# A wait for landing at every fourth group of gathers, and fewer signals from TensorE, in a two-stage graph network

## The chip, the cores and the metric

The kernel runs on one core of a Trainium2 chip. The metric is the device time of one execution in microseconds; lower is better.

## The reference

A graph of 6250 nodes with 256 features and 106250 edges, sorted by destination: 100000 random ones and one loop at each node. Two networks are applied in turn, each to a normalised copy of `x`, and added to `x`. All numbers are float32.

```
# first network: 3 layers, 8 edge types
for l in range(3):
    xr = einsum('nd,rde->rne', x, W_rel[l])          # 8 x 6250 x 256
    agg = segment_sum(xr[edge_type, src], dst, 6250)
    x = relu(agg + x @ W_root[l] + bias[l])
# second network: attention over the incoming edges
h = x @ Wv + bv
e = (h @ wq + bq)[src] + (h @ wk + bk)[dst]
c = where(e > 0, e, 0.2 * e)
ex = exp(c - segment_max(c, dst)[dst])
attn = ex / segment_sum(ex, dst)[dst]
out = segment_sum(h[src] * attn[:, None], dst)
```

## The kernel before

The nodes are taken as 49 tiles of 128. Before each layer of the first network every tile is multiplied by the layer's 8 relation matrices (and its root matrix), and the 8 products of each node go to a table in HBM (`table`). A layer then needs, for each edge, one row of that table. The loops at the nodes are added apart, so that some 100000 edges are left; they stand in 787 chunks of 128 edges.

**Gathers.** GpSimd (POOL in the profile) fetches a chunk with one indirect DMA: 128 rows of 1 KB into one slot of `ring` in SBUF (line 674). Four chunks are a group (a "quad"), 197 groups make a pass, and there are four passes: one for each layer and one for the attention, where rows of `h_table` are fetched. The ring has room for 10 groups. Each place in it has a semaphore, `landed[n % 10]`, which the DMAs of group n raise by 16 each. From group 10 on POOL waits before a group until its place is free: in the layers by `quad_done`, which TensorE raises; in the attention by `released`, which the sync engine raises once the sums that read the old rows are done.

**TensorE in a layer.** For a tile of destinations, `sum_windows` waits for each quad's landing and adds its rows into 32-row windows of PSUM (`pair_ps`, line 1753). Two quads are a pair and fill one PSUM bank; there are 99 pairs, the last with one quad. `sum_tile` (line 1767, `both_sums`) then adds the windows up for the tile. Of the pairs that a tile needs newly, some two, the first half is summed before the turn of the last tile (`turn_sum`) and the rest after it. In the first two layers `transform` (line 1659) follows: the new features of the last tile times the next layer's matrices, in `NB` = 5 PSUM banks, 0 to 3 with two relations each and 4 with the root product. In the third layer it is `to_h`.

**Who waits for TensorE.** ScalarE copies finished pairs to SBUF (`keep_pairs`, line 1501) and banks 0 to 2 of a transform (line 1507). VectorE builds the masks for the windows, reusing two buffers (`mask_windows`, line 960), copies bank 3 (line 914), and adds the loops' products from the banks (line 939, bank q after its copy, tracked by `evacuated[q]`). Both wait for banks by counts of `transformed[b]`, 5 per transform. The sync engine stores the table from `stage`, for a layer's last tile bank by bank; the next pass's gathers wait until the whole table is stored.

Engines run their own instruction lists in order, as written; semaphores alone tie them together.

Of the kernel before, what the change touches and what calls it, by code (L numbers as in the profile page):

```python
# [20 lines left out]
def gnn_program(nc, x, src, dst, etype, w_rel, w_root, bias, wv, bv, wq, bq, wk, bk, out):  # L21
    N, D = x.shape
    E = src.shape[0]
    L, R = w_rel.shape[0], w_rel.shape[1]
    K = D // P
    NT = (N + P - 1) // P
# [3 lines left out]
    USES = [PAIRS + 1, PAIRS]  # L30
# [22 lines left out]
    GROUPS = -(-CH // GROUP)  # L53
    RINGS = 10
# [17 lines left out]
    BATCH = 16  # L72
    WINDOW = P // GROUP
    SPAN = 7
    PAIR = 2
    NP = -(-GROUPS // PAIR)
    SUM_RING = 4
# [40 lines left out]
    def gathers_to(l, n):  # L118
        of_ring = range(n % RINGS, GROUPS, RINGS)
        return sum(len(chunks_of(g)) * (l + (g <= n)) for g in of_ring)  # L120
# [13 lines left out]
    with ctx:  # L134
# [3 lines left out]
        def sem(name):  # L138
            return ctx.enter_context(nc.semaphore(name))
# [135 lines left out]
        NB = R // 2 + 1  # L275
# [54 lines left out]
        transformed = sems("transformed", 2)  # L330
# [2 lines left out]
        features_stored, features_loaded = sems("features_stored", 2), sems("features_loaded", 2)  # L333
        landed = sems("landed", RINGS)
        in_order = sem("in_order")
        quad_done, pair_kept = sem("quad_done"), sem("pair_kept")
        window_masked, tile_masked = sem("window_masked"), sem("tile_masked")
        row_step = sem("row_step")
        ROWS_SPREAD, REL_TURNED, REL_KEPT, ROWS_PLACED, ROWS_KNOWN = 3, 4, 6, 7, 8
# [138 lines left out]
        def _(pool):  # L478
# [185 lines left out]

            def gather_pass(l, table, width):
                if l:
                    pool.wait_ge(quad_done, l * GROUPS)
                for n in range(GROUPS):
                    if n >= RINGS and l < L:
                        pool.wait_ge(quad_done, l * GROUPS + n - RINGS + 1)  # L670
                    elif n >= RINGS:
                        pool.wait_ge(released, n - RINGS + 1)
                    for c in chunks_of(n):
                        pool.indirect_dma_start(  # L674
                            slot(c % RING, width), None, table,
                            bass.IndirectOffsetOnAxis(ap=code[:, c:c + 1], axis=0)).then_inc(landed[n % RINGS], 16)
# [203 lines left out]
        def _(dve):  # L880
# [72 lines left out]
            def mask_windows(l, first, end):  # L953
                for k in range(first, end):
                    chunks = range(CHUNKS_AT_ONCE * k, min(CHUNKS_AT_ONCE * (k + 1), CH))
                    if l or k > 1:
                        reused = l * GROUPS + (2 * PAIR * (k - 1) if k > 1 else 0)
                        dve.wait_ge(quad_done, reused)
                    shape = [P, len(chunks), WINDOW]
                    nc.vector.tensor_tensor(window_masks(k)[:, 0:len(chunks), :],  # L960
                                            rel_T[:, chunks[0]:chunks[-1] + 1].unsqueeze(2).to_broadcast(shape),
                                            node_row[:, 0:WINDOW].unsqueeze(1).to_broadcast(shape), ALU.is_equal
                                            ).then_inc(window_masked, 1)
# [275 lines left out]
            for l in range(L - 1):  # L1239
# [5 lines left out]
                for i in range(NT):  # L1245
                    j, b = divmod(i, 2)
# [10 lines left out]
            def sum_and_normalise(i, j, b, last=False):  # L1257
                dve.wait_ge(added, tile_added(L - 1, i))
                nc.vector.tensor_tensor(summed[:, :], sum_ps[b][:, 0:D], root[:, i, :], ALU.add  # L1259
                                        ).then_inc(summed_ready, 1)  # L1260
                dve.wait_ge(summed_ready, i + 1)
                dve.wait_ge(x_loaded[b], 16 * (j + 1))
                nc.vector.scalar_tensor_tensor(root[:, i, :], summed[:, :], 0.0, x_tile[:, b, :], ALU.max, ALU.add
                                               ).then_inc(residual_ready, 1)
                settle(dve, i + 1)
                dve.wait_ge(residual_ready, i + 1)
                statistics(root[:, i, :], NT + i)
                normalise(root[:, i, :], L * USES[b] + j, b)
                upcoming_masks(L - 1, i + 2)
                if last:  # L1270
                    dve.wait_ge(quad_done, L * GROUPS)
                    nc.vector.tensor_scalar(code[:, :], code[:, :], R.bit_length() - 1, None, ALU.arith_shift_right
                                            ).then_inc(code_shifted, 1)

# [166 lines left out]
        def _(act):  # L1441
# [51 lines left out]

            def keep_pairs(l, pairs):
                for p in pairs:
                    act.wait_ge(quad_done, l * GROUPS + min(PAIR * (p + 1), GROUPS))
                    if l or p >= SUM_RING:
                        act.wait_ge(added, tile_added(l, tiles_of_pair(p - SUM_RING) - 1) if p >= SUM_RING
                                    else tile_added(l, -1))
                    width = D * (min(PAIR * (p + 1), GROUPS) - PAIR * p)  # L1500
                    nc.scalar.copy(pair_sums(p)[:, 0:width], pair_ps[p % 2][:, 0:width]).then_inc(pair_kept, 1)  # L1501
# [13 lines left out]
            for l in range(L - 1):  # L1515
                conv_head(l)
                for i in range(NT + 1):
                    early, late = new_pairs(i) if i < NT else ((), ())
                    keep_pairs(l, early)
                    if i:  # L1520
                        j, b = divmod(i - 1, 2)
                        use = (l + 1) * USES[b] + j
# [7 lines left out]
            for i in range(NT + 1):  # L1530
# [4 lines left out]
                if i:  # L1535
                    j, b = divmod(i - 1, 2)
# [101 lines left out]
        def _(pe):  # L1638
# [5 lines left out]
                    last = nc.tensor.transpose(turn_ps[:, k, :], z[:, b, k * P:(k + 1) * P], ident[:, :])  # L1644
                last.then_inc(turned[b], 1)

            def transform(step, use, b, banks, first=False, lead=False, between=None):
                found = None
                if banks[0] == 0:
                    pe.wait_ge(xT_ready[b], use + 1)  # L1650
                for q in banks:
                    pe.wait_ge(evacuated[q], CREDIT + step)
                    if step == 0:
                        pe.wait_ge(first_weights[q], 16 * K)
                    if not first and q < R // 2 and not lead:
                        pe.wait_ge(root_step, loops_done(step - NT - 1, 2 * q + 2))
                    width = min(512, (R + 1) * D - 512 * q)
                    for k in range(K):
                        last = nc.tensor.matmul(bank[q][:, 0:width], xT[:, b, k, :],  # L1659
                                                weights[:, k, 512 * q:512 * q + width],  # L1660
                                                start=(k == 0), stop=(k == K - 1))
                    last.then_inc(transformed[b], 2 if first and q == NB - 2 else 1)
                    if q == 0 and between:
                        found = between()
                return found

            AHEAD = list(range(NB - 2))
            REST = list(range(NB - 2, NB))
            FIRST_REST = REST[:-1]
# [46 lines left out]
            for g in range(LOOPS // GROUP):  # L1716
                pe.wait_ge(node_masks_ready, 2 * GROUP * (g + 1))
                for k in range(GROUP):
                    last = nc.tensor.matmul(bank[NB - 1][:, 0:NT], node_masks[:, g % 2, k, :], tile_kinds[:, g % 2, k, :],
                                            start=(g == k == 0), stop=(g == LOOPS // GROUP - 1 and k == GROUP - 1))  # L1720
# [22 lines left out]
            def sum_windows(l, pairs):  # L1743
                for p in pairs:
                    if l or p > 1:
                        pe.wait_ge(pair_kept, l * NP + p - 1 if p > 1 else l * NP)
                    for q in range(PAIR * p, min(PAIR * (p + 1), GROUPS)):
                        k = GROUP * q // CHUNKS_AT_ONCE
                        pe.wait_ge(window_masked, l * MASK_BATCHES + k + 1)
                        pe.wait_ge(landed[q % RINGS], 16 * gathers_to(l, q))  # L1750
                        for c in chunks_of(q):
                            at_row = c % GROUP * WINDOW
                            last = nc.tensor.matmul(pair_ps[p % 2][at_row:at_row + WINDOW, q % PAIR * D:(q % PAIR + 1) * D],  # L1753
                                                    window_masks(k)[:, c % CHUNKS_AT_ONCE, :], slot(c % RING, D),
                                                    start=True, stop=True)
                        last.then_inc(quad_done, 1)

            def sum_tile(l, i, j, b):
                pe.wait_ge(tile_masked, l * NT + i + 1)
# [14 lines left out]
            for l in range(L - 1):  # L1774
                far_conv(l)
                pe.wait_ge(weights_loaded, weights_of(l + 1))
                for i in range(NT + 1):
                    early, late = new_pairs(i) if i < NT else ((), ())
                    sum_windows(l, early)
                    if i:  # L1780
                        j, b = divmod(i - 1, 2)
                        turn_sum(l, j, b)
                    sum_windows(l, late)
                    if i:
                        transform((l + 1) * NT + i - 1, (l + 1) * USES[b] + j, b, AHEAD + REST)
                    if i < NT:
                        sum_tile(l, i, i // 2, i % 2)

# [123 lines left out]
```

## Time and profile before

| | us |
|---|---|
| median of 3 runs (4534.32 to 4538.51) | 4536.65 |
| the profiled execution | 4541.31 |
| its span, first to last instruction | 4539.6 |
| POOL busy / TensorE busy in the span | 3133.2 / 3226.8 |
| first gather of the pass 0, 1, 2, 3 | 375.7, 1432.4, 2475.2, 3506.0 |
| last gather of pass 3 starts | 4504.15 |

Times in the trace count from the start of the span. POOL's busy time covers the writing of a gather's descriptors, not the transfer; the transfer is over when the semaphore of its group has its count. "Idle before" an instruction is the time that its engine did nothing just before it, with what ended that; "issue" means that nothing in the profile is seen to have ended it. The granted TensorE clock is 0.807 of full speed on average.

### The profile page before, as it was taken

How to read it: one execution, taken by the hardware profiler on the slowest of the kernel's cores; microseconds unless marked ns; L12 is line 12 of the kernel's file. 1: busy time of each engine (PE TensorE's matmuls, PEld its weight loads, DVE VectorE, ACT ScalarE, POOL GpSimd, SP SyncE). 2: the span in 40 equal slices, each digit the busy share in tenths (PEclk: the TensorE clock that was granted, in tenths of full speed). 3: DMA queues.
4: the chain of work that ended last, by engine and by line, in shares of the span. 5: the costliest groups of instructions: out<-in, count | busy, mean ns of one | idle time of the engine just before them, and what ended most of it. 6: DMA issues, size and time to landing. Idle time of an engine off the chain costs nothing.

```text
span 4539.6 us, 48781 instructions
## 1 busy us (share of the span) xinstructions
PE 3226.8 (71%) x14171; PEld 1954.6 (43%) x14171; DVE 1889.0 (42%) x4736; ACT 1221.0 (27%) x2949; POOL 3133.2 (69%) x3305
## 2 busy tenths in 40 slices
PE   9997877777785777777776454544454677777777
PEld 4444444444342343434333232322232566666666
DVE  4445555554553333333333222222222555555554
ACT  2231111111111111111111000000001576767676
POOL 2135777777774777777775777777775777777775
PEclk9997888888887888888888666666666788888888
DMA  6545666666664444444443344444443444444443
GB/s 214 188 180 193 210 211 203 218 201 209 212 212 142 149 155 153 158 150 158 150 150 129 113 116 117 115 117 115 115 116 97 116 118 118 118 119 120 120 118 87
DMA packets 239996, 680.98 MB, mean 150 GB/s; under 512 B 60188, under 2 KB 111988, under 8 KB 215028
## 3 DMA queue, kind: packets, MB, share of 16 engines
q0 software_dynamic: 152400, 419.03, 32.2%
q1 hardware_dynamic: 73256, 245.85, 14.6%
q10 hardware_dynamic: 14076, 12.93, 1.0%
q8 instruction: 124, 2.03, 0.2%
q14 instruction: 140, 1.15, 0.1%
HBM read 501.99 MB, written 175.58 MB: 149 GB/s over the span
## 4 chain that ended last, share of the span: by engine, by line
POOL 44%; PE 27%; issue 17%; DMA 5%; ACT 4%; DVE 3%; ACTq 0%; DVEq 0%; POOLq 0%; SPq 0%
POOL ring L674 44%; PE bank L1659 10%; PE both_sums L1767 5%; PE pair_ps L1864 4%; DMA ring<-table,code 4%; ACT masks L1565 2%; PE pair_ps L1753 2%; PE bank L1814 2%; PE bank L1796 2%; PE bank L1820 2%; ACT wide L1542 1%; DVE chunk_max L1382 1%; DVE wide L1306 1%; ACT stage L1581 0%; PE turn_root L1644 0%
## 5 line engine op out<-in xcount | busy, mean ns | idle before, releaser
L674 POOL DMA_INDIRECT ring<-table,code x2361 | 2307.6, 977 | 842.5 <-issue 742.0
L1659 PE MATMUL bank<-wide,xT 128*128 128x512 f32 x2352 | 1189.5, 663 | 3.6 <-ACT xT L1445 3.6
L1753 PE MATMUL pair_ps<-ring,masks 128*32 128x256 f32 x4722 | 447.0, 471 | 1022.2 <-DMA ring<-table,code 997.8
L674 POOL DMA_INDIRECT ring<-h_table,code x787 | 749.4, 952 | 274.4 <-issue 256.4
L1659 PEld LDWEIGHTS bank<-wide,xT 128*128 128x128 f32 x2352 | 491.0, 215 | 652.4 <-issue 646.2
L1501 ACT COPY masks<-pair_ps 128x512 f32<-128x512 f32 x297 | 173.1, 583 | 1847.4 <-PE pair_ps L1753 1847.4
L1753 PEld LDWEIGHTS pair_ps<-ring,masks 128*32 128x32 f32 x4722 | 121.7, 119 | 1238.1 <-issue 1153.7
L1767 PE MATMUL both_sums<-masks 128*128 128x256 f32 x2058 | 540.7, 421 | 1.6 <-ACT masks L1501 1.6
L1864 PE MATMUL pair_ps<-ring,stage 128*128 x1764 | 508.6, 437 | 41.9 <-ACT stage L1581 41.8
L1767 PEld LDWEIGHTS both_sums<-masks 128*128 128x128 f32 x2058 | 449.3, 218 | 83.4 <-issue 3.3
L1864 PEld LDWEIGHTS pair_ps<-ring,stage 128*128 128x128 f32 x1764 | 370.4, 222 | 104.1 <-issue 52.6
L939 DVE SCALAR_TENSOR_TENSOR root<-bank,loops,root 128x256 f32<-128x256 f32 x686 | 331.0, 483 | 168.3 <-ACT stage L1507 125.4
L939 DVE SCALAR_TENSOR_TENSOR root<-bank,loops,bias_row 128x256 f32<-128x256 f32 x98 | 47.4, 484 | 746.6 <-ACT stage L1507 746.4
L1371 DVE TENSOR_SCALAR masks<-masks,ring 128x128 f32<-128x128 f32 x882 | 195.4, 306 | 307.2 <-SPq L803 234.8
L1259 DVE TENSOR_TENSOR stage<-both_sums,root 128x256 f32<-128x256 f32 x49 | 20.8, 425 | 709.7 <-PE both_sums L1767 709.7
L1507 ACT COPY stage<-bank 128x512 f32<-128x512 f32 x294 | 172.0, 585 | 495.8 <-PE bank L1659 495.8
L1565 ACT ACTIVATE masks<-node_row,local 128x128 f32<-128x128 f32 x931 | 282.6, 397 | 0.0
L1820 PE MATMUL bank<-ident,wide 128*128 128x128 f32 x931 | 166.2, 306 | 124.4 <-ACT wide L1575 124.4
L1814 PE MATMUL bank<-ident,masks 128*128 128x128 f32 x931 | 185.0, 333 | 87.5 <-issue 57.8
L1542 ACT ACTIVATE wide<-bank,low_key 128x512 f32<-128x512 f32 (+1 forms) x245 | 162.7, 664 | 281.3 <-PE bank L1814 281.3
L1306 DVE SCALAR_TENSOR_TENSOR wide<-bank,key,wide 128x512 f32<-128x512 f32 (+1 forms) x245 | 176.3, 720 | 135.2 <-ACT wide L1542 135.0
L1814 PEld LDWEIGHTS bank<-ident,masks 128*128 128x128 f32 x931 | 145.5, 175 | 129.9 <-issue 111.7
(247 smaller groups left out, 2643.7 us busy)
## 6 DMA issues: line engine op xcount, KB each, us to landing
table<-stage SPq DMA_DIRECT2D x144, 1024.0 KB
back<-table SPq DMA_DIRECT2D x49, 1024.0 KB
ring<-table,code POOLq DMA_INDIRECT x2361
ring<-h_table,code POOLq DMA_INDIRECT x787
h_table<-stage SPq DMA_DIRECT2D x49, 130.0 KB, 2.6
back<-h_table ACTq DMA_DIRECT2D x49, 130.0 KB, 2.2
features<-xT SPq DMA_DIRECT2D x49, 128.0 KB, 4.0
first_T<-features SPq DMA_DIRECT2D x49, 128.0 KB, 3.6
```

Of the source, the lines that this page charges most:

```text
L674: pool.indirect_dma_start(slot(c % RING, width), None, table, bass.IndirectOffsetOnAxis(ap=code[:, c:c + 1], axis=0)).then_inc(landed[n % ...
L939: nc.vector.scalar_tensor_tensor(root[:, i, :], bank[t // 2][:, t % 2 * D:(t % 2 + 1) * D], loop_weight(i, t), root[:, i, :] if t else bia ...
L1306: return nc.vector.scalar_tensor_tensor(part, score_ps[c % 2][:, 0:part.shape[1]], key[:, bass.ds(i, 1)], part, ALU.add, ALU.max)
L1371: last = nc.vector.tensor_scalar(masks[:, b, s, :], masks[:, b, s, :], -FAR, source, ALU.mult, ALU.add)
L1542: return nc.scalar.activation(part, score_ps[c % 2][:, 0:part.shape[1]], ACT.Identity, scale=SLOPE, bias=low_key[:, bass.ds(i, 1)])
L1565: last = nc.scalar.activation(masks[:, b, s, :], node_row[:, :], ACT.Abs, scale=-1.0, bias=local[:, bass.ds(i, 1), s])
L1659: last = nc.tensor.matmul(bank[q][:, 0:width], xT[:, b, k, :], weights[:, k, 512 * q:512 * q + width], start=(k == 0), stop=(k == K - 1))
L1753: last = nc.tensor.matmul(pair_ps[p % 2][at_row:at_row + WINDOW, q % PAIR * D:(q % PAIR + 1) * D], window_masks(k)[:, c % CHUNKS_AT_ONCE, ...
L1767: last = nc.tensor.matmul(sum_ps[b][:, 0:D], masks[:, b, s, :], quad_sums(first_quad(i) + s), start=(s == 0 and l > 0), stop=(s == SPAN - 1))
L1814: last = nc.tensor.transpose(score_ps[c % 2][:, s % GROUP * P:(s % GROUP + 1) * P], masks[:, b, s, :], ident[:, :])
L1820: last = nc.tensor.transpose(attn_ps[c % 2][:, s % GROUP * P:(s % GROUP + 1) * P], scores[b][:, s * P:(s + 1) * P], ident[:, :])
L1864: last = nc.tensor.matmul(pair_ps[b][:, 0:D], attn_slot(s), at_offset(where[0][s]) if s < SLOTS else own_rows[:, b, 0:D], start=(s == 0), ...
```

## The change

POOL gets one more wait. With `DRAIN` = 4, before groups 4, 8, 12, ..., 196 of each pass it waits until all DMAs of the group before have landed. TensorE signals `pair_done` once for each pair, where it signalled `quad_done` for each quad, and all who waited for quads wait for pairs. In the transforms between layers (`by_part`) it signals after bank 1 (raising `transformed` by 2) and after bank 4 (by 3), where it signalled each bank; the sum is 5 as before. Nothing is computed otherwise.

```diff
+    DRAIN = 4
...
                 if l:
-                    pool.wait_ge(quad_done, l * GROUPS)
+                    pool.wait_ge(pair_done, l * NP)
                 for n in range(GROUPS):
+                    if n and n % DRAIN == 0:
+                        pool.wait_ge(landed[(n - 1) % RINGS], 16 * gathers_to(l, n - 1))
                     if n >= RINGS and l < L:
-                        pool.wait_ge(quad_done, l * GROUPS + n - RINGS + 1)
+                        pool.wait_ge(pair_done, l * NP + (n - RINGS) // PAIR + 1)
...
-                        reused = l * GROUPS + (2 * PAIR * (k - 1) if k > 1 else 0)
-                        dve.wait_ge(quad_done, reused)
+                        reused = l * NP + (2 * (k - 1) if k > 1 else 0)
+                        dve.wait_ge(pair_done, reused)
...
-                    act.wait_ge(quad_done, l * GROUPS + min(PAIR * (p + 1), GROUPS))
+                    act.wait_ge(pair_done, l * NP + p + 1)
...
-                    last.then_inc(transformed[b], 2 if first and q == NB - 2 else 1)
+                    if not by_part:
+                        last.then_inc(transformed[b], 2 if first and q == NB - 2 else 1)
+                    elif q in PARTS_END:
+                        last.then_inc(transformed[b], PARTS_END[q])
...
+            PARTS_END = {1: 2, NB - 1: NB - 2}
...
-                        last.then_inc(quad_done, 1)
+                    last.then_inc(pair_done, 1)
...
-                        transform((l + 1) * NT + i - 1, (l + 1) * USES[b] + j, b, AHEAD + REST)
+                        transform((l + 1) * NT + i - 1, (l + 1) * USES[b] + j, b, AHEAD + REST, by_part=True)
```

No instruction changes its place; what changes are the waits. On POOL at the start of pass 0 there stood (rows are instructions of the program in order, x3 means three alike, each DMA a gather, the ring's first 40 slots ahead of any wait):

```order
L674 DMA ring<-table,code 128x256 x40
L674 DMA ring<-table,code 128x256 [waits quad_done]
L674 DMA ring<-table,code 128x256 x3
L674 DMA ring<-table,code 128x256 [waits quad_done]
L674 DMA ring<-table,code 128x256 x3
L674 DMA ring<-table,code 128x256 [waits quad_done]
```

and with the change, at the same place (line 677 there is the gather), there stand:

```order
L677 DMA ring<-table,code 128x256 x16
L677 DMA ring<-table,code 128x256 [waits landed3]
L677 DMA ring<-table,code 128x256 x15
L677 DMA ring<-table,code 128x256 [waits landed7]
L677 DMA ring<-table,code 128x256 x7
L677 DMA ring<-table,code 128x256 [waits pair_done]
L677 DMA ring<-table,code 128x256 x3
L677 DMA ring<-table,code 128x256 [waits pair_done]
L677 DMA ring<-table,code 128x256 x3
L677 DMA ring<-table,code 128x256 [waits pair_done,landed1]
```

Every 16 gathers the first gather of a group now waits for the landing of the group that POOL issued just before it, from group 12 on beside its wait for a free place.

## Rows read from the trace of the kernel before

**Rows 1.** The page: the chain that ended last, shares by engine.
```profile
POOL 44%; PE 27%; issue 17%; DMA 5%; ACT 4%; DVE 3%; ACTq 0%; DVEq 0%; POOLq 0%; SPq 0%
```
**Rows 2.** Windows, line 674 alone, pass 0 and 3: length, POOL busy, clock, DMA.
```profile
375.70:1389.50 1013.80, 774.33 (x787) 0.85 0.63 209
...
3506.00:4505.20 999.20, 749.44 (x787) 0.82 0.44 118
sum 4025.20, POOL 3057.08; mean POOL 764.27
```
**Rows 3.** Groups by line, POOL: busy, mean ns | idle before, what ended it.
```profile
L674 POOL DMA_INDIRECT ring<-table,code x2361 | 2307.6, 977 | 842.5 <-issue 742.0 <-DMA table<-stage 81.4 <-PE pair_ps L1753 19.2
L674 POOL DMA_INDIRECT ring<-h_table,code x787 | 749.4, 952 | 274.4 <-issue 256.4 <-SPq L814 17.9
```
**Rows 4.** Timeline, POOL, pass 1: start, length, engine, line; idle before.
```profile
2009.48 0.95 POOL L674 DMA_INDIRECT ring<-table,code  x1 [0.30 <-issue]
2010.73 1.46 POOL L674 DMA_INDIRECT ring<-table,code  x1 [0.30 <-issue]
```
**Rows 5.** Waits, TensorE and POOL, whole span: us in total, times, longest.
```profile
PE pair_ps L1753 <- DMA ring<-table,code: 997.8, 308, 10.6
...
POOL ring L674 <- PE pair_ps L1753: 19.2, 63, 0.3
POOL ring L674 <- SPq L814: 17.9, 25, 1.2
```
**Rows 6.** Chain, pass 2: start, length, what (a DMA from its issue's start).
```profile
3159.29 2.77 DMA ring<-table,code
3162.06 0.14 issue
```
**Rows 7.** Windows, end of pass 2: length, PE, PEld, DVE, ACT, POOL, clock, DMA share, GB/s.
```profile
3483.20:3483.50 0.30, 0.30 (x2) 0.21 (x2) 0.00 (x0) 0.00 (x0) 0.00 (x0) 0.50 0.20 55
3483.50:3484.00 0.50, 0.50 (x3) 0.41 (x2) 0.00 (x0) 0.00 (x0) 0.00 (x0) 0.50 0.03 8
3484.00:3485.00 1.00, 1.00 (x3) 0.75 (x3) 0.00 (x0) 0.00 (x0) 0.00 (x0) 0.50 0.00 0
```
**Rows 8.** Timeline: last gather of pass 2; pass 3, gathers and the VectorE reads behind.
```profile
3480.44 0.95 POOL L674 DMA_INDIRECT ring<-table,code  x1 [0.30 <-issue]
...
4175.32 0.94 POOL L674 DMA_INDIRECT ring<-h_table,code  x1 [0.30 <-issue]
...
4178.40 0.87 DVE L1371 TENSOR_SCALAR masks<-masks,ring 128x128 f32<-128x128 f32 x4 [1.78 <-SPq L803]
...
4504.15 1.04 POOL L674 DMA_INDIRECT ring<-h_table,code  x1 [0.30 <-issue]
...
4508.36 0.87 DVE L1371 TENSOR_SCALAR masks<-masks,ring 128x128 f32<-128x128 f32 x4 [2.14 <-SPq L803]
```
**Rows 9.** Chain, end of pass 0: the landing of group 195.
```profile
1384.06 7.16 DMA ring<-table,code
```
**Rows 10.** Timeline, the last transform before pass 1, its last steps.
```profile
1426.48 0.58 ACT L1507 COPY stage<-bank 128x512 f32<-128x512 f32 x1 [1.13 <-PE bank L1659]
1427.16 1.07 DVE L939 SCALAR_TENSOR_TENSOR root<-bank,loops,root 128x256 f32<-128x256 f32 x2 [0.65 <-ACT stage L1507]
1428.00 1.03 PE L1659 MATMUL turn_root<-wide,xT 128*128 128x256 f32 x4
1428.20 0.69 DVE L914 COPY stage<-bank 128x512 f32<-128x512 f32 x1
```
**Rows 11.** Chain, from that transform to the first gather of pass 1.
```profile
1428.92 2.32 DMA table<-stage
...
1431.31 1.10 issue
```
**Rows 12.** Timeline, POOL, the first gathers of pass 3.
```profile
3506.02 0.94 POOL L674 DMA_INDIRECT ring<-h_table,code  x1 [24.63 <-issue]
3507.26 0.95 POOL L674 DMA_INDIRECT ring<-h_table,code  x1 [0.30 <-issue]
```

More of the change, by code:

```diff
@@ L335, in gnn_program @@
         in_order = sem("in_order")
-        quad_done, pair_kept = sem("quad_done"), sem("pair_kept")
+        pair_done, pair_kept = sem("pair_done"), sem("pair_kept")
         window_masked, tile_masked = sem("window_masked"), sem("tile_masked")
@@ L1270, in sum_and_normalise @@
                 if last:
-                    dve.wait_ge(quad_done, L * GROUPS)
+                    dve.wait_ge(pair_done, L * NP)
                     nc.vector.tensor_scalar(code[:, :], code[:, :], R.bit_length() - 1, None, ALU.arith_shift_right
@@ L1645, in turn, with transform @@
                 last.then_inc(turned[b], 1)
-            def transform(step, use, b, banks, first=False, lead=False, between=None):
+            def transform(step, use, b, banks, first=False, lead=False, between=None, by_part=False):
                 found = None
```

## The prediction

> **What bounds the kernel now.** I read the page first: POOL holds 44% of the chain that ended last, against 27% for TensorE, and a further 17% is "issue", time in which an engine waited for nothing that the profile shows [rows 1]. The second view is the busy time in the four passes. Each issues 787 gathers in 999 to 1014 us, and POOL is busy for only 749 to 774 us of each [rows 2]. The third is the list of POOL's groups, which says where the rest goes: 842.5 us of idle time before the 2361 table gathers, 742.0 of it "issue", and 256.4 of 274.4 before the others [rows 3]. So POOL hardly waits for anybody. The timeline shows it as a clock: 0.94 us of descriptor work, 0.30 us of gap, the next gather 1.25 us after the last, with now and then a gather of 1.0 to 1.5 us [rows 4]. 787 times 1.25 is 984 us, and the four passes together are 4025 us of the 4540.
>
> Everybody else follows. TensorE waits 997.8 us for landings of table gathers, 308 times [rows 5]; it works at POOL's heels. So a microsecond in which POOL issues nothing in a pass is a microsecond at the end, unless the pass has slack on POOL. Little is seen: its waits for releases of ring slots are 19.2 us in 63 cases, none over 0.3 us, which is the usual gap, and 17.9 us in 25 cases, all in the attention pass (pass 3) [rows 5].
>
> **The change part by part.**
>
> The drain. At groups 4, 8, ..., 196 of 197 POOL waits until the group that it has just issued has landed: 49 waits in a pass, 196 in all. Behind the waiting gather stand all later gathers of the pass, and behind these TensorE. The price of one is landing time, counted from the start of the last gather, plus the time from the landing to the next start, less the 1.25 us after which the next gather would have started anyway.
>
> Landing with a follower: in a quiet stretch the chain gives 2.77 us from the start of a group's last gather to its landing [rows 6]. But a drained gather has no follower. The trace has that case only at the end of each pass. The last gather of pass 2, the third, starts at 3480.44; DMA engines still work at 3483.20 to 3483.50 (share 0.20) and 3483.50 to 3484.00 (0.03), and from 3484.00 on nothing runs [rows 7, 8]. That is 3.1 to 3.6 us, though no other queue disturbs it. Pass 3 confirms it one relay further on: VectorE reads a group 3.08 us after its last gather started when POOL goes on behind it (4175.32 to 4178.40, group 131), and 4.21 us after when nothing comes behind (4504.15 to 4508.36) [rows 8]. So landing without a follower costs 0.8 to 1.1 us more than 2.77; I take 3.6, the bounds are 2.77 and 3.9.
>
> From landing to POOL's next start no row shows it alone. TensorE needs 0.14 us after a landing [rows 6], POOL needed 1.10 us where a branch stood between [rows 11], and its gap between two gathers is 0.30 us [rows 4]. The wait stands on the gather itself, with no branch, so I take 0.25, near the gap. One drain: 3.6 + 0.25 - 1.25 = 2.6 us. Times 196: 510 us.
>
> What lies under it. In pass 3 POOL has the 17.9 us of waits; 25 usual gaps of 0.30 in them are no waits, so 10 us go: a slower POOL will not have to wait for a release. In pass 0, the first, landings are later where a table store and the load of a block of table rows run together; counted from the pass's first gather, the drained groups come into this stretch in its last quarter (the last one, 1384.06, lands after 7.16 us instead of 2.77) [rows 9]. That is some 13 drains; at the most 13 x (7.16 - 3.6) = 46 us, at the least nothing, since the longer period moves gathers away from these transfers. I take 15.
>
> TensorE's signals. A signal once in a pair instead of once in a quad takes nothing from the path: ScalarE copies a whole pair before and after, VectorE's masks wait for an even number of quads, and ring slots, freed in pairs, are freed far ahead (no wait over 0.3 us, [rows 5]). Worth nothing; its cover is the ring's ten groups.
>
> Two signals in a transform. Banks 0 and 1 become known after bank 1, banks 2 to 4 only at the end. Inside a pass this makes ScalarE's and VectorE's copies and the table stores late by 2 to 3 us a tile; TensorE's waits for landings hide it, which are on average 3.2 us each now [rows 5] and grow with the drain. At the end of passes 0 and 1 it is on the path: transform, VectorE's copy of bank 3, store (2.32 us), next pass [rows 11]. Now bank 3 is copied at 1428.20, just after its matmuls, since the adds of banks 0 to 2 are already done [rows 10]. After the change ScalarE's copy of bank 2 (0.58) starts at the transform's end, near 1429.05, two adds from it follow (1.07), and only then bank 3's copy: 1430.8, which is 2.6 us later. Twice: 5 us.
>
> Sum: 510 + 15 - 10 + 5 = 520 us. The profiled execution took 4541.31 us, 1.7 more than its span and 4.7 more than the median of the runs. 4541.3 + 520 = 5061 in a profile; as a median of runs **5057 us**.
>
> **The rivals.**
>
> *Landing stays as it is.* If the 3.1 to 3.6 us at the pass ends belong to the end and not to the missing follower, a drain costs 2.77 + 0.25 - 1.25 = 1.77, or 1.66 with TensorE's 0.14: 325 to 347 us. With the same small terms (15 - 10 + 5) and the 4.7 us to the median that is 4870 to 4895 us. For it: drained groups have POOL's queue empty behind them, so nothing competes. Here a page speaks against me: the Trainium skill, "DMA: Bandwidth & Descriptors", section "Latency and other measured facts", says that the fixed cost of a DMA is mostly the memory's answer and becomes smaller under lighter load. By that rule landing would be at most 2.77 and this rival would be right. The two pass ends [rows 7, 8] show the opposite sign. Chance 0.14.
>
> *Worse than that.* The drained landings of pass 0 are disturbed throughout (46 instead of 15), landing is 3.9 and the restart 0.30, and the release loop of pass 3, which now has a drain in it, is again the slower one. 2.95 x 196 = 578, + 46 + 5 and 20 for the loop: 649, or 5185 us; with half of that excess over the forecast 5120. Chance 0.10.
>
> *Not slower: gathers become cheaper after a drain.* POOL's 0.94 + 0.30 us could contain a wait for room in its descriptor queue, which a drain would empty. It decides when the 16 gathers between two drains each become cheaper by 2.6 / 16 = 0.16 us, that is from 1.25 to 1.09; at 1.05 the time would be 4541 + 520 - 630 = 4430. Against it: pass 3 starts on an empty queue after 24.63 us of idling, and its gathers take 0.94 and 0.95 us at a gap of 0.30 from the first on [rows 12]. Chance 0.02.
>
> *The wait costs nothing.* It would have to be fulfilled when POOL comes to it, 1.25 us after the last gather started. The shortest landing in the rows is 2.77 [rows 6]. Then only the 5 us of the pass ends are left: 4542. Chance 0.02.
>
> **How the numbers follow.** The forecast (one drain at 2.0 to 2.85 us, 4940 to 5105) has 0.72, the rivals 0.14, 0.10, 0.02 and 0.02. The range 4880 to 5125 leaves out the last two, half of the first rival and half of the second, together 0.16. Faster by over 0.2% (about what a measurement of this kernel can tell from no change) has 0.02, within 0.2% 0.02, slower 0.96.
>
> **What would show it.** Right: POOL's group of table gathers keeps its mean of some 975 ns, and a new releaser appears in front of it, the landing of gathers, 196 times with some 2.9 us of idle time each (2.6 and the usual 0.30). Passes 0 to 3 grow by some 142, 127, 127 and 117 us, TensorE's waits for landings grow, the stretch before the first gather stays at 376 us, and the gaps behind passes 0 and 1 grow by 2 to 3 us. Wrong: idle times of 2.0 us (first rival), gathers well under 0.94 us (the third), or a pass that grows by more or less than its drains, which would mean that something other than POOL sets the pace in it. The weakest term is the landing without a follower, read from two pass ends: 0.1 us off is 20 us.

## The result and the profile after

The changed kernel takes **4900.89 us** (median of 8 runs, 4892.65 to 4906.28) against 4538.14 (8 runs): a ratio of 1.0801, 95% interval 1.0789 to 1.0813. That is 363 us more, where I had forecast 520; 4901 lies inside the range and 156 us under the point. It lies also under the stretch that I had called the forecast (4940 to 5105); the range holds it because it takes in half of the first rival.

The profiled execution has a span of 4896.6 us, 357.0 more than before. Its chain that ended last, by engine, to be held against [rows 1]:

```profile
POOL 56%; issue 19%; DMA 12%; PE 11%; DVE 1%; ACT 0%; POOLq 0%; DVEq 0%; SPq 0%; ACTq 0%
```

TensorE's share has fallen from 27 to 11%, POOL's and DMA's have grown: the chain now runs along POOL and, at each wait for a landing (a drain), through the landing. POOL's groups by line (busy, mean ns | idle before, what ended it) answer to [rows 3]:

```profile
L677 POOL DMA_INDIRECT ring<-table,code x2361 | 2309.0, 978 | 1123.0 <-issue 708.9 <-DMA ring<-table,code 325.3 <-DMA table<-stage 83.5
L677 POOL DMA_INDIRECT ring<-h_table,code x787 | 747.4, 950 | 355.3 <-issue 246.8 <-DMA ring<-h_table,code 108.2 <-SPq L817 0.3
```

A gather costs what it cost (978 and 950 ns against 977 and 952). New is the releaser "DMA ring<-table,code". The waits, TensorE and POOL, whole span (us in total, times, longest), give the counts:

```profile
PE pair_ps L1760 <- DMA ring<-table,code: 1208.2, 317, 13.0
...
POOL ring L677 <- DMA ring<-table,code: 325.3, 147, 4.1
POOL ring L677 <- DMA ring<-h_table,code: 108.2, 49, 3.2
```

There are 147 + 49 = 196 waits of 433.5 / 196 = 2.21 us. I had said 2.9 for the forecast and 2.0 for the first rival. Without the 0.30 us that stand before every gather, 374.7 us are lost in them, 1.91 us in each. The passes, as windows of the gather's line (length, POOL busy, clock, DMA share, GB/s), beside [rows 2]:

```profile
376.60:1503.00 1126.40, 778.78 (x787) 0.81 0.57 188
1542.10:2632.40 1090.30, 763.34 (x787) 0.79 0.44 142
2671.90:3764.20 1092.30, 766.80 (x787) 0.65 0.37 107
3786.90:4866.90 1080.00, 747.32 (x787) 0.84 0.40 110
sum 4389.00, POOL 3056.25; mean POOL 764.06
```

4389.0 against 4025.2: 363.8 us more, in the passes 112.6, 84.4, 86.0 and 80.8. POOL's busy time, summed over the passes, is the same to a microsecond. One drain in the quiet of pass 2, in POOL's timeline:

```profile
3001.62 0.95 POOL L677 DMA_INDIRECT ring<-table,code  x1 [0.30 <-issue]
3002.87 0.95 POOL L677 DMA_INDIRECT ring<-table,code  x1 [0.30 <-issue]
3005.87 0.95 POOL L677 DMA_INDIRECT ring<-table,code  x1 [2.05 <-DMA ring<-table,code]
3007.12 0.95 POOL L677 DMA_INDIRECT ring<-table,code  x1 [0.30 <-issue]
```

and the same place in the chain (start, length, what):

```profile
3002.87 2.74 DMA ring<-table,code
```

The last gather before the wait starts at 3002.87, its group has landed 2.74 us later, at 3005.61, and POOL starts again 0.26 us after that. So in a quiet stretch a drained landing takes 2.74 us, as good as the same as with a follower (2.77, [rows 6]), not the 3.6 that I had put in. The price is 2.74 + 0.26 - 1.25 = 1.75 us. Over all 196 waits the landing is 2.90 us on the mean (2.21 - 0.26 + 0.95), since some land late: the last 13 of pass 0 after 3.7 to 4.8 us, and some in pass 3.

At the end of pass 0 the chain has VectorE's copy of bank 3 behind ScalarE's copy of bank 2 and an add, as forecast (beside [rows 9 to 11]):

```profile
1495.00 4.26 DMA ring<-table,code
...
1535.70 0.88 PE turn_root L1662 x4
...
1536.60 0.59 ACT stage L1510
...
1537.27 0.49 DVE root L942
...
1538.26 0.69 DVE stage L917
...
1538.97 2.32 DMA table<-stage
```

The matmuls end at 1536.57 and the copy starts 1.69 us later; before, it started at the end of its own bank.

### The profile page after: what moved, and what is told of

Its sections match the earlier page's. It is cut to its first block, busy times and chain, and to the rows that moved or that the text cites. A ratio compares the mean times of both kernels' runs of the same rounds, so it can differ in the third digit from the quotient of the medians.

```text
span 4896.6 us, 48969 instructions
## 1 busy us (share of the span) xinstructions
PE 3280.9 (67%) x14171; PEld 1951.2 (40%) x14171; DVE 1870.8 (38%) x4736; ACT 1223.7 (25%) x2949; POOL 3132.4 (64%) x3305
## 4 chain that ended last, share of the span: by engine, by line
POOL 56%; issue 19%; DMA 12%; PE 11%; DVE 1%; ACT 0%; POOLq 0%; DVEq 0%; SPq 0%; ACTq 0%
POOL ring L677 56%; DMA ring<-table,code 9%; PE bank L1662 9%; DMA ring<-h_table,code 3%; PE both_sums L1774 1%; PE pair_ps L1760 0%; PE turn_root L1647 0%; PE turn_root L1662 0%; PE pair_ps L1871 0%; DVE stage L917 0%; DMA table<-stage 0%; PE both_sums L1771 0%; PE bank L1803 0%; DVE z L908 0%; DVE stats L897 0%
## 5 line engine op out<-in xcount | busy, mean ns | idle before, releaser
L1760 PE MATMUL pair_ps<-ring,masks 128*32 128x256 f32 x4722 | 473.3, 495 | 1227.8 <-DMA ring<-table,code 1208.2
L1662 PE MATMUL bank<-wide,xT 128*128 128x512 f32 x2352 | 1227.0, 681 | 3.3 <-ACT xT L1448 3.3
L1662 PEld LDWEIGHTS bank<-wide,xT 128*128 128x128 f32 x2352 | 505.9, 222 | 679.8 <-issue 674.4
L1871 PE MATMUL pair_ps<-ring,stage 128*128 x1764 | 497.2, 430 | 1.0 <-ACT stage L1584 0.9
L1821 PE MATMUL bank<-ident,masks 128*128 128x128 f32 x931 | 173.9, 316 | 203.2 <-DVE wide L1309 138.1
L1821 PEld LDWEIGHTS bank<-ident,masks 128*128 128x128 f32 x931 | 127.9, 163 | 259.0 <-issue 246.1
L952 DVE SCALAR_TENSOR_TENSOR root<-back,loops,root 128x256 f32<-128x256 f32 x392 | 192.7, 492 | 12.2
```

Of the source, the lines that this page charges most:

```text
L952: nc.vector.scalar_tensor_tensor(root[:, i, :], back[:, b, t * D:(t + 1) * D], loop_weight(i, t), root[:, i, :], ALU.mult, ALU.add).then_i ...
L1821: last = nc.tensor.transpose(score_ps[c % 2][:, s % GROUP * P:(s % GROUP + 1) * P], masks[:, b, s, :], ident[:, :])
L1871: last = nc.tensor.matmul(pair_ps[b][:, 0:D], attn_slot(s), at_offset(where[0][s]) if s < SLOTS else own_rows[:, b, 0:D], start=(s == 0), ...
```

## The experiments

### Which part of the change costs it

The wait alone, with TensorE's signals as before (`drain_only`):

```diff
+    DRAIN = 4
...
                 for n in range(GROUPS):
+                    if n and n % DRAIN == 0:
+                        pool.wait_ge(landed[(n - 1) % RINGS], 16 * gathers_to(l, n - 1))
```

> The kernel before with the wait at every fourth group alone; all signals as they were. Theory A (the wait on POOL is the whole change in time, each one costs the landing, 2.75 us, plus 0.26 less 1.25): within 10 us of the changed kernel, 4890 to 4905, with 49 waits in each pass. Theory B (a part of the 363 us comes from the two signals in a transform, which delay the table stores): at least 20 us under the changed kernel.

Measured: 4887.41 us (4882.23 to 4889.2), ratio 1.0768 [1.0752, 1.0785]: 349.6 us of the 363. POOL's waits for landings are those of the changed kernel, 433.8 us:

```profile
POOL ring L677 <- DMA ring<-table,code: 325.9, 147, 4.6
POOL ring L677 <- DMA ring<-h_table,code: 107.9, 49, 3.1
```

The complement (`signals_only`) is the change without the two lines that wait.

> The changed kernel without the wait: signals once in a pair and twice in a transform. Theory A: 3 to 6 us above the kernel before, all of it between passes 0 and 1 and between passes 1 and 2 (2 to 3 us each), no pass longer. Theory B: 20 us or more above it, and passes 0 and 1 longer, as late stores meet the gathers.

Measured: 4547.14 us against 4537.78, ratio 1.0022 [1.0013, 1.0031]: 9 us, more than I had given it. So this was taken apart. `parts_only` has the two signals of a transform alone (from its edit):

```diff
...
-                    last.then_inc(transformed[b], 2 if first and q == NB - 2 else 1)
+                    if not by_part:
+                        last.then_inc(transformed[b], 2 if first and q == NB - 2 else 1)
+                    elif q in PARTS_END:
+                        last.then_inc(transformed[b], PARTS_END[q])
...
```

> Of the change only the two signals in a transform: transformed is raised after bank 1 and after bank 4, quads are still signalled one by one, no wait on POOL. My prediction: 2.6 us at the end of pass 0 and of pass 1, nothing elsewhere: +5 us, 4543. From the run with both signal edits (gaps behind passes 0 and 1 grew by 1.0 and 4.5 us in its profile): 4543 to 4544. If it carries all that both signal edits cost: 4547. Rival: it is nothing, 4538, and the pairs cost it all.

Measured: 4543.95 us against 4538.54, ratio 1.0013 [1.0004, 1.0022]: 5.4 us. `pairs_only` has the signal for pairs of quads alone, with all who wait for it (from its edit):

```diff
...
-                        last.then_inc(quad_done, 1)
+                    last.then_inc(pair_done, 1)
...
```

> Of the change only the signal once for each pair of quads; transforms still signal bank by bank, no wait on POOL. My prediction: nothing, 4538 us. Rival: releases of ring places, known later by one quad, or masks that wait for a pair, hold somebody up: the 3 to 4 us that the two signals of a transform leave unexplained of the 9, 4542.

Measured: 4538.41 us, ratio 1.0000 [0.9991, 1.0009]: nothing that 4 us could show. The two together make 5.3 of the 9.4 us that they cost in one kernel; with intervals of 4 us either way this difference is not settled.

Where the 5.4 us lie is seen in the chain of `parts_only` before pass 2, from the last landing of pass 1 on (start, length, what):

```profile
2452.83 7.13 PE bank L1659 x16
2459.96 0.88 PE turn_root L1659 x4
2460.86 0.59 ACT stage L1507
...
2464.66 0.42 DVE z L1233
...
2466.04 7.13 PE bank L1659 x16
2473.17 0.88 PE turn_root L1659 x4
2474.07 0.59 ACT stage L1507
...
2475.73 0.69 DVE stage L914
```

The bank copy starts 9.69 us after the first matmul of the last transform (2466.04 to 2475.73); in the kernel before the chain has it 7.17 us after (2464.08 to 2471.25): the 2.5 us that I had worked out. But the transform before it is on this chain too: ScalarE's copy, VectorE's adds and the normalising of the next tile (`z`) stand between the two, which therefore start 13.2 us apart (before: 12.45). The one before that starts 15.35 us ahead of it in place of 14.13. So the gap behind pass 1 (from the end of the last gather to the start of the next) grows by 4.5 us (36.9 to 41.4).

In this execution the gap behind pass 0 did not grow (41.6 against 42.9), but the 2.5 us are there too. The chain has the last transform and the copy 9.70 us apart:

```profile
1416.10 7.13 PE bank L1659 x16
...
1425.80 0.69 DVE stage L914
```

In the kernel before they are 7.17 us apart (1421.03 to 1428.20 [rows 10]). What hides it is the first transform behind the landing of group 195: 7.07 us here, 9.11 us before. The windows of this transform and the eight matmuls ahead of it have (length, PE, PEld, DVE, ACT, POOL, clock, DMA share, GB/s) in `parts_only`, and then in the kernel before:

```profile
1388.90:1396.61 7.71, 7.70 (x25) 3.48 (x26) 2.21 (x5) 1.66 (x3) 0.00 (x0) 1.00 0.29 119
1391.36:1401.54 10.18, 10.18 (x25) 4.30 (x26) 2.83 (x6) 2.34 (x4) 0.00 (x0) 0.75 0.01 5
```

The granted clock was 1.00 here (TensorE had stood idle for 3.46 us before it) and 0.75 there (6.12 us). With the wait the first gap is 39.2 us in the changed kernel and 36.8 with the wait alone, 2.4 us apart. So the two signals cost 2.5 us behind pass 0 and some 4.5 behind pass 1, 7 us, which agrees with both medians (5.4 and 9.4, each within 4).

### Is it the wait, or what it waits for

`drain_one_back` keeps 49 waits in a pass, but for the group before the last one, which has mostly landed by then (against the wait alone):

```diff
-                        pool.wait_ge(landed[(n - 1) % RINGS], 16 * gathers_to(l, n - 1))
+                        pool.wait_ge(landed[(n - 2) % RINGS], 16 * gathers_to(l, n - 2))
```

> The kernel before with a wait of the same count and place, but for the landing of the group before the preceding one (n - 2). Theory A (what costs is the wait's length, not the wait): the group has landed 2.75 us after its last gather started, and POOL comes to the wait 6.25 us after that, so within 5 us of the kernel before; only in pass 0, where landings reach 7.9 us, may some waits last. Theory C (each wait costs by itself, in POOL's sequencer or by a restart): 196 times 0.2 us or more, 40 us upward.

Measured: 4537.42 us, ratio 1.0001 [0.9992, 1.0010]. To within 4 us the 196 waits cost nothing by themselves; what costs is the time to the landing.

### Why 3.6 us at the ends of the passes

The step of my sum that failed was the landing of a gather without a follower. Its four cases in the kernel before, the last gather of each pass, take 3.88, 3.58, 3.59 and 3.59 us to the semaphore's last rise in the trace; drained gathers in the quiet take 2.74. Either it is the end, or it is that gather: by the graph, its list of rows has 18 edges and 110 zeros behind them. `end_reversed` issues the last group's three gathers in the opposite order:

```diff
-                    for c in chunks_of(n):
+                    for c in reversed(chunks_of(n)) if n == GROUPS - 1 else chunks_of(n):
```

> The kernel before, with the three gathers of each pass's last group issued in reverse order (chunk 786 first, 784 last). It asks why the last gather of a pass lands 3.6 us after its start where drained gathers in the middle landed after 2.75. Theory D (it is the chunk: the last chunk is filled up with padding, whose indices are all the same row): now the last gather issued, chunk 784, lands 2.7 to 2.8 us after its start, and packets of the padded one run on behind its neighbours. Theory E (it is the end: nothing follows): the last gather issued still lands after 3.5 us or more. The time stays within 0.3% either way.

Measured (one execution, 4539.48 us): the gather that is now the last lands after 2.71, 2.87, 3.35 and 2.89 us. At the end of pass 3 the timeline has

```profile
4502.29 1.05 POOL L674 DMA_INDIRECT ring<-h_table,code  x1 [0.30 <-issue]
4505.80 0.87 DVE L1371 TENSOR_SCALAR masks<-masks,ring 128x128 f32<-128x128 f32 x4 [1.43 <-SPq L803]
```

VectorE reads 3.51 us after the last gather's start, where it was 4.21 [rows 8]. So it goes with the list of rows, in three of four passes clearly; the 3.35 of pass 2 I can't explain. The counter-test puts this list into the drains (`drain_hot`):

```diff
                     for c in chunks_of(n):
+                        of = CH - 1 if n % DRAIN == DRAIN - 1 and c % GROUP == GROUP - 1 else c
...
-                            bass.IndirectOffsetOnAxis(ap=code[:, c:c + 1], axis=0)
+                            bass.IndirectOffsetOnAxis(ap=code[:, of:of + 1], axis=0)
```

> The wait of the change alone, and the last of the four gathers of every drained group (groups 3, 7, ..., 195) takes the index list of the pass's last chunk in place of its own. The rows of those 49 chunks are left out of the sums of each pass, and the last chunk's are fetched instead. By the graph, that list has 18 edges; the other 110 of its 128 entries are 0, one and the same row. Theory D (the 3.6 us at the ends of the passes belong to this list, 110 fetches of one row, and not to the missing follower): a drained landing takes 3.4 to 3.5 us, as at the ends of the passes, in place of 2.75, 192 waits x 0.65 to 0.75 = 125 to 145 us, so 5010 to 5030 us, near my forecast for the wait. Theory E (3.6 us belong to the end of the pass whatever is fetched): 4887 us as with the wait alone, landings 2.75.

Measured: 5012.66 us (5003.3 to 5015.89), ratio 1.1049 [1.1032, 1.1066], which is 125 us over the wait alone. POOL's groups by line, and a drain in the chain:

```profile
L678 POOL DMA_INDIRECT ring<-table,code x2361 | 2295.4, 972 | 1209.4 <-issue 702.3 <-DMA ring<-table,code 419.2 <-DMA table<-stage 80.6
L678 POOL DMA_INDIRECT ring<-h_table,code x787 | 745.9, 948 | 388.0 <-issue 247.2 <-DMA ring<-h_table,code 140.5 <-SPq L818 0.3
```

```profile
2214.28 3.53 DMA ring<-table,code
2218.07 0.94 POOL ring L678
```

The gathers cost no more on POOL (972 ns), but the landing in this line takes 3.53 us instead of 2.74. POOL waits 559.7 us for landings, 125.9 more than with the wait alone (433.8). Theory D stands: 3.5 us belong to this list wherever it is issued. That it is the row fetched 110 times is what sets the list apart; no list with another share of repeats was run.

### Does the price add up, and what is it made of

`drain_every8` waits at groups 8, 16, ..., 192 (against the wait alone):

```diff
-                    if n and n % DRAIN == 0:
+                    if n and n % 8 == 0:
```

> The wait of the change alone, at groups 8, 16, ..., 192 instead of 4, 8, ..., 196: 24 in a pass in place of 49. Theory A (every wait on the path costs the same and nothing is caught up between two of them): the wait alone cost 349.6 us for 4 x 48 waits that count, 1.82 us each; 96 of them are 175 us, 4713 us, within 10. Theory of slack (somebody behind POOL has room in which a short loss is caught up, and only the frequent waits use it up): below 4690 us. A further cost that each wait brings by crowding the next (burst of TensorE work after it) would show as less than proportional too.

Measured: 4711.51 us, ratio 1.0381 [1.0365, 1.0397]: 173 us, with 175 for exactly half. Nothing of note is caught up between two drains. That the half is met to 2 us is in part chance: in pass 0 POOL idles 2.87 us at a wait here and 2.52 with 49 waits, in the other passes as long as there to 0.03 us.

`drain_one_gather_on` waits for the same landing, but before the second gather of the group:

```diff
                     for c in chunks_of(n):
+                        if n and n % DRAIN == 0 and c == GROUP * n + 1:
+                            pool.wait_ge(landed[(n - 1) % RINGS], 16 * gathers_to(l, n - 1))
```

> The wait of the change alone, but it stands before the second gather of groups 4, 8, ..., 196, not before the first: POOL issues one gather more before it waits for the same landing. Theory A (a wait costs landing + 0.26 us less what POOL would have done anyway): 2.75 + 0.26 - 2 x 1.25 = 0.51 us in place of 1.76, times 192 = 98 us; with the late landings of pass 0 (some 20 us) and up to 8 us back at the ends of the passes 4645 to 4655 us. Theory of an empty queue (the price is that POOL's queue runs empty and must start again): less than that, near 4540, since here the queue still holds a gather when POOL waits.

Measured: 4656.12 us (4654.38 to 4661.85), ratio 1.0261 [1.0244, 1.0278]: 118 us in place of 350. A drain in its timeline, pass 1:

```profile
2035.48 0.95 POOL L677 DMA_INDIRECT ring<-table,code  x1 [0.30 <-issue]
2036.73 0.95 POOL L677 DMA_INDIRECT ring<-table,code  x1 [0.30 <-issue]
2038.52 0.94 POOL L677 DMA_INDIRECT ring<-table,code  x1 [0.83 <-DMA ring<-table,code]
```

Idle 0.83 instead of 0.30: 0.53 us lost, with 0.51 worked out. So the price is landing + 0.26 us less what POOL issues meanwhile, each gather of it worth 1.25 us. The theory of the empty queue, 4540, falls: 118 us are left though the queue still holds a gather. And no price of an empty queue is seen beside the wait, since behind a drain POOL starts after 0.26 us and its gathers cost what they cost before.

### Does it matter which groups are drained

`drain_phase2` waits at groups 2, 6, ..., 194 (against the wait alone):

```diff
-                    if n and n % DRAIN == 0:
+                    if n % DRAIN == 2:
```

> The wait of the change alone, but at groups 2, 6, ..., 194 in place of 4, 8, ..., 196: as many waits, for the landings of groups 1, 5, ..., 193. In passes 1 to 3 these groups land after 2.75 to 2.8 us as well. In pass 0 of the kernel with the wait alone they land after 4.95 us on the mean, where the groups that it waits for (3, 7, ...) land after 3.20. Theory of the phase (a tile of nodes is 787 / 49 = 16 gathers, four groups, so the table's stores and the row loads fall on the same group of four in every tile, and the wait meets them or misses them all through pass 0): pass 0 grows by 49 x (4.95 - 3.20) = 86 us more than with the wait at 4, 8, ...; the last wait counts here too (+7): 4980 us, 4950 to 5000. Rival (the transfers move along with POOL's waits, so that the landing waited for is undisturbed again): 4887 to 4895.

Measured: 4928.24 us (4918.56 to 4932.47), ratio 1.0865 [1.0847, 1.0883]: 41 us over `drain_only`, between the two theories. POOL's waits in pass 0 (us in total, times, longest), with the wait at 2, 6, ..., and then with the wait at 4, 8, ... alone:

```profile
POOL ring L677 <- DMA ring<-table,code: 147.3, 49, 6.0
```

```profile
POOL ring L677 <- DMA ring<-table,code: 123.3, 49, 4.6
```

24 us more, not 86: the landings waited for take 3.71 us on the mean, where the same groups took 4.95 with gathers behind them (`drain_only`). So both theories hold in part: these landings stay disturbed, but less than with gathers behind them. Why less, whether because the other transfers move along with POOL or because no gather competes, no run here separates. The gaps behind the passes are larger by 4.8, 2.4 and 1.5 us, since here the last wait of a pass counts (below). Together that is 33 us, and the spans of the two profiled executions differ by 30; the medians differ by 41. The profiled execution was the fastest of its four (4918.56 us), so the trace does not show the rest.

## Why the prediction was right in kind and 156 us too high

**POOL sets the pace: right.** What POOL loses in a pass is lost at the end. Half the waits cost half, and waits that find their landing done cost nothing that 4 us could show. POOL's gathers did not become cheaper after a drain (the third rival falls), and the wait was not fulfilled on arrival (the fourth falls). The second, a landing of 3.9 us, lies still further off than the forecast.

**The landing without a follower: wrong, and nearly the whole error.** I put 3.6 us; it is 2.74 in the quiet, so a drain costs 1.75 to 1.76 us there and not 2.6. Drained groups were to cost 510 us and 15 for their disturbance in pass 0; POOL lost 374.7 in them, 150 us less. The rest of the error is 12 us that I had not seen (below). The rows [rows 7, 8] were read rightly, but their two cases differ from a drained gather in two things, the missing follower and the list of rows, and I saw only the first.

So what came true is the first rival, to which I gave 0.14, in its price (1.77 us a drain) and with its sum 6 us too low. Its reason, that 3.6 us belong to the end of a pass, is not what the runs showed: they belong to the list. That 4901 lies in my range is owed to the width of the range, not to the forecast. The rule on which the rival leaned, of the Trainium skill, "DMA: Bandwidth & Descriptors", section "Latency and other measured facts" (less load on the memory, less fixed cost), is not contradicted by the drained landings, but they show no gain by it either: in the quiet passes a drained landing (2.74) is no shorter, beyond 0.03 us, than one with a follower (2.77, [rows 6]).

**Landing to restart: right.** 0.26 us against 0.25.

**Pass 0: right in kind, a little small.** Its waits lose 121.8 us in all, the ones of pass 1 102.5 (49 each): 19 us, where I had 15. They lie where I had put them, in the last quarter: the last 13 drained landings take 3.7 to 4.8 us.

```profile
POOL ring L677 <- DMA ring<-table,code: 121.8, 49, 4.1
...
POOL ring L677 <- DMA ring<-table,code: 102.5, 49, 3.3
```

**Pass 3's releases: right.** The 17.9 us of waits [rows 5] have become 0.3. Its 49 waits cost 108.2 less 49 times 0.30, 93.5 us, and the pass grew by 80.8.

**Signals: right behind pass 0, too small behind pass 1.** The pair signal costs nothing that is seen. The two signals of a transform make the copy of bank 3 late by 2.5 us at the end of either pass, as forecast (2.6). But behind pass 1 the transforms before the last one also wait for VectorE, which brings another 2 us: some 7 us by the chains in place of 5, and 5.4 by the medians, with 4 us of doubt.

**What I had not seen.** The 49th wait of a pass stands before its last three gathers and waits for group 195. TensorE's work behind the pass's end starts from this very landing, as the chain shows (1495.00), and so does not become late by it. The gaps between the passes and the tail (from the last gather's end to the end of the span) shrink: with the wait alone 36.8, 35.0, 22.9 and 32.0 us where they were 42.9, 36.9, 24.6 and 34.4, 12 us in all (of the first gap some 2 because group 195 lands after 5.25 us instead of 7.16 [rows 9] in these executions).

**The sum with the measured terms.** 374.7 in the waits - 10 - 12 + 5 = 358 us; the spans differ by 357, the medians by 363.

## What to carry to other kernels

A wait for the newest transfer in a chain of issues costs its landing time plus the restart, less what the engine would have issued meanwhile; here a wait one issue later cost a third (118 us of 350), and one four issues later nothing that 4 us could show. Before a duration is taken from the one place where the trace has a case, list everything in which this case differs from the one it stands for: here the last transfer of a loop was also the padded one. A signal that is moved to a later point must be followed through every turn of the loop behind it, not only the last.

## What the runs showed of the hardware

- In the quiet passes an indirect gather of 128 rows of 1 KB lands 2.74 to 2.77 us after its start, with or without a gather behind it; with a list that has 110 of 128 entries on one row it takes 3.5 us, and POOL's own share (0.94 to 0.95 us) does not change.
- From the last rise of a semaphore to the start of the indirect DMA that waits for it POOL takes 0.26 us, no more than its usual gap of 0.30 us between two gathers: the rest of a wait is landing time.
